# Chunk 0 in the order of the loop, the routing table by scatter, and paired decay products

**Trace summary.** The page is one execution under the profiler, slowest core; times in us unless marked ns, Lnnn a source line. Parts: engine busy times, 40 slices in busy tenths (PEclk is TensorE's granted clock), DMA queues, the critical chain, the costliest instruction groups (busy, mean ns, idle before and its releaser), DMA issues.

```text
span 666.5 us, 19844 instructions
## 1 busy us (share of the span) xinstructions
PE 603.1 (90%) x7922; PEld 505.3 (76%) x7922; DVE 439.1 (66%) x1100; ACT 274.9 (41%) x578; POOL 189.6 (28%) x143
## 2 busy tenths in 40 slices
PE   2987389599999999999999999999999999999795
PEld 2887258478887888788878887888788878887673
DVE  5784866576676758585858485848585868575522
ACT  3665011045443444345343544453435343445331
POOL 3120000203332334142423233233324332432423
PEclk9989569789999999999999999999999999999988
DMA  9967952962332332323141514142414232231422
GB/s 285 295 193 207 228 169 98 333 203 65 58 70 36 68 57 56 56 55 67 29 84 28 88 26 80 28 87 42 80 26 89 42 74 32 39 53 26 64 34 31
DMA packets 61708, 61.30 MB, mean 92 GB/s; under 512 B 6145, under 2 KB 56002, under 8 KB 61474
## 3 DMA queue, kind: packets, MB, share of 16 engines
q1 hardware_dynamic: 48610, 44.90, 24.6%
q0 software_dynamic: 11840, 14.42, 14.9%
q10 hardware_dynamic: 1168, 0.71, 0.4%
HBM read 41.27 MB, written 23.07 MB: 97 GB/s over the span
## 4 chain that ended last, share of the span: by engine, by line
PE 82%; DVE 8%; issue 3%; DMA 2%; ACT 2%; POOL 1%; ACTq 0%; DVEq 0%; POOLq 0%
PE PS L560 11%; PE PS L552 10%; PE LL L438 10%; PE PS L377 9%; PE YB L527 4%; PE PS L393 4%; PE YB L483 4%; PE PS L354 3%; PE PS L371 3%; PE YB L481 3%; PE YB L314 2%; PE YB L508 2%; PE PS L363 2%; PE PS L408 2%; PE YB L512 2%
## 5 line engine op out<-in xcount | busy, mean ns | idle before, releaser
L1408 POOL DMA_INDIRECT out<-ys,dst_row x39 | 66.3, 1699 | 205.4 <-DVE ys L989 162.9
L552 PEld LDWEIGHTS PS<-xsT,w1s 128*128 128x128 f32 x624 | 73.8, 192 | 6.9 <-issue 5.8
L560 PE MATMUL PS<-w,hsT 128*128 x312 | 78.0, 394 | 0.8 <-ACT hsT L1266 0.8
L552 PE MATMUL PS<-xsT,w1s 128*128 128x128 f32 x624 | 78.1, 278 | 0.0
L909 DVE COPY_PREDICATED AP_<-msk,LL 128x256 f32<-128x256 uint32 x96 | 51.2, 533 | 39.2 <-PE LL L438 38.3
L438 PEld LDWEIGHTS LL<-R,K 64*64 64x64 f32 x3072 | 55.0, 137 | 28.7 <-issue 14.2
L438 PE MATMUL LL<-R,K 64*64 64x32 f32 x3072 | 65.8, 224 | 10.7 <-DVE D L927 8.6
L1266 ACT ACTIVATE hsT<-PS,b1c 128x128 f32<-128x128 f32 x156 | 44.4, 367 | 66.8 <-PE PS L552 66.8
L1394 POOL DMA_INDIRECT xs<-xn_d,src_row x39 | 46.2, 1186 | 69.5 <-PE PS L541 61.4
L560 PEld LDWEIGHTS PS<-w,hsT 128*128 128x128 f32 x312 | 58.3, 193 | 9.7 <-issue 1.4
L874 DVE SCALAR_TENSOR_TENSOR mix<-PS,vec,ba 128x256 f32<-128x256 f32 x150 | 65.1, 476 | 0.6 <-issue 0.2
(11 more groups left out here) (167 smaller groups left out, 1098.7 us busy)
## 6 DMA issues: line engine op xcount, KB each, us to landing
w<-in_W SPq DMA_DIRECT2D x16, 512.0 KB, 8.3
cd<-cdh_d SPq DMA_DIRECT2D x32, 160.0 KB, 4.8
cd<-cdl_d SPq DMA_DIRECT2D x32, 160.0 KB, 5.3
b2t<-in_b SPq DMA_DIRECT2D x39, 128.0 KB, 3.1
w<-in_x SPq DMA_DIRECT2D x8, 512.0 KB, 8.8
xn_d<-w SPq DMA_DIRECT2D x8, 512.0 KB
out<-in_x SPq DMA_DIRECT2D x8, 512.0 KB, 10.8
out<-res POOLq DMA_DIRECT2D x16, 256.0 KB, 4.5
```

The lines of the kernel that those rows point to most:

```text
L552: i1 = pe.matmul(FB[:, k * P:(k + 1) * P], w1s[:, cc, k, :], xsT[:, cc, :], start=(cc == 0), stop=(cc == 1))
L560: i1 = pe.matmul(FB[:, 0:C], hsT[:, k, :], w2[:, bass.ds(number[f] * (HC * C) + k * C, C)], start=(k == 0), stop=(k == HC - 1))
L1408: pool.indirect_dma_start(io["out"], bass.IndirectOffsetOnAxis(dst_row[:, f:f + 1], 0), ys[:, f % 2, :], None, compute_op=ALU.add).then_in ...
```

**Starting point.**

| | before |
|---|---|
| time, median of 3 runs | 670.07 us (669.49 to 672.68) |
| profiled execution, its own time | 667.76 us |
| its span | 666.5 us |
| busy share of PE (TensorE) / DVE (VectorE) / ACT (ScalarE) / POOL (GpSimd) | 90% / 66% / 41% / 28% |
| share of the chain of waits: PE / DVE / issue / DMA / ACT | 82% / 8% / 3% / 2% / 2% |

**Computes.**

```python
xn = layernorm(x)
x  = x + attention(xn) + ffn(xn)
# attention: x_last = xn one token back
b_a = x_last - xn;  xx = xn + b_a * miu_x
h   = tanh(xx @ A).reshape(5, B*T, 32)               # the "codes"
miu = einsum('smk,skc->smc', h, Bp) + lam            # five mixtures
w_in, k_in, v_in, r_in, g_in = xn + b_a * miu
w = td_miu + tanh(w_in @ tdA) @ tdB                  # decay
k = k_in @ Wk.T * exp(min(w, 0)); v = v_in @ Wv.T; r = r_in @ Wr.T
g = tanh(g_in @ Wg1) @ Wg2
y = wkv6(r, k, v, w, u)      # per head: y_t = r_t (S + u k_t v_t);  S = S exp(w_t) + k_t v_t
attention = (groupnorm(y) * gamma + beta) * g @ Wo.T
# ffn
probs = softmax(xn @ Wr + br); e = argmax(probs)
ffn   = (relu(xn @ W1[e] + b1[e]) @ W2[e] + b2[e]) * max(probs)
```

**Patch.** The codes of pair 0 are read back from HBM after the seventh round instead of after the eighth, those of pair 1 after the eighth. The front of (0, 0) then stands alone, and its levels run beside the front of (1, 0), in the order of the loop; the first half of the loop has no expert tiles, and the two that it had go to later halves. The list of rows of every tile (row and probability) is no longer multiplied out of one-hot matrices: GpSimd scatters 32 groups of 128 pairs into a table in HBM and reads it back once. The weights of the experts are loaded before that. The two decay products of a unit are split by sequence into pairs that use different columns (down) or rows (up) of TensorE; the second writes both banks, so it waits for the third mixture, and the key product waits for the exponentials of the decay.

```diff
-EACH = [2 + h % 2 for h in range(NU - 2)]
+EACH = [0 if h == 0 else 2 if h > 3 and h % 3 == 1 else 3 for h in range(NU - 2)]
...
-    return 2 * n + u + 1 if c == 0 else 5 * seq(u, c) + n + 1
+    return 5 * seq(u, c) + n + 1
...
-        tw = sb("tw", [TDR, UN])
+        tw = sb("tw", [UB * TDR, P])
...
-        PS = [ctx.enter_context(nc.psum_tensor(f"PS{n}", [P, 512], F32)) for n in range(4)]
+        G2 = ctx.enter_context(nc.psum_tensor("G2", [P, 1024], F32))
+        F2 = ctx.enter_context(nc.psum_tensor("F2", [P, 1024], F32))
         YB = ctx.enter_context(nc.psum_tensor("YB", [P, 1024], F32))
-        G = PS[0:2]
-        FA, FB = PS[2], PS[3]
+        G = [G2[:, 0:512], G2[:, 512:1024]]
+        FA, FB = F2[:, 0:512], F2[:, 512:1024]
...
-            return [FA, FB][USE[name] % 2] if (u, c) == (1, 0) else G[(USE[name] + u) % 2]
+            return G[(USE[name] + u) % 2]
+
+        def both(u, c):
+
+            return G2[:, :].rearrange("p (b n) -> p b n", b=UB)
...
-            def rows_of_tiles(g):
-
-                pe.wait_ge(s["slot"], 7)
-                pe.wait_ge(s["ohp"], g + 1)
-                for t in range(8 * g, 8 * g + 8):
-                    i1 = pe.matmul(Y[:, 0:2 * FT], at_row[:, t, :], at_tile[:, t, :], start=(t == 0), stop=(t == NT - 1))
-                if g == 3:
-                    i1.then_inc(s["inv"])
...
-                    if q > 1:
+                    if q:
                         pe.wait_ge(s["r"], q)
-                        if q == 2:
-                            pe.wait_ge(s["tg"], 1)
-                    elif q:
-                        pe.wait_ge(s["step"], 9)
+                    else:
+                        pe.wait_ge(s["bst"], 1)
+                        pe.wait_ge(s["sc"], NJ - 1)
...
-                    i1 = pe.matmul(bk[0:TDR, 0:UN], tdA[:, cc, :], mixed_in(u, c, 0, cc), start=(cc == 0), stop=(cc == 1))
+                    for b in range(UB):
+                        i1 = pe.matmul(bk[TDR * b:TDR * (b + 1), 0:P], tdA[:, cc, :], mixed_in(u, c, 0, cc)[:, b * P:(b + 1) * P],
+                                       start=(cc == 0), stop=(cc == 1), tile_position=(0, TDR * b))
                 i1.then_inc(s["tA"])
...
             def decay_up(u, c):
                 q = seq(u, c)
                 pe.wait_ge(s["tw"], q + 1)
-                bk = bank(u, c, "d")
+                pe.wait_ge(s["m"], nth(u, c, 2))
+
                 for cc in range(CC):
-                    i1 = pe.matmul(bk[:, cc * UN:(cc + 1) * UN], tdB[:, cc * P:(cc + 1) * P], tw[:, :], start=True, stop=True)
+                    for b in range(UB):
+                        rows = slice(TDR * b, TDR * (b + 1))
+                        i1 = pe.matmul(both(u, c)[:, b, cc * P:(cc + 1) * P], tdB[rows, cc * P:(cc + 1) * P], tw[rows, :],
+                                       start=True, stop=True, tile_position=(TDR * b, 0))
                 i1.then_inc(s["tB"])
...
-                pe.wait_ge(s["m"], nth(u, c, 2))
+                pe.wait_ge(s["d"], q + 1)
...
+                mixed(u, c + 1, 2)
                 if fa is not None:
                     down(fa)
-                mixed(u, c + 1, 2)
                 decay_up(u, c + 1)
                 level(*v, 1)
+                read_out(u, c, 1)
                 key(u, c + 1)
-                read_out(u, c, 1)
                 level(*v, 2)
...
+                    ln_codes(j - 1)
                     ln_logits(j - 1)
-                    ln_codes(j - 1)
+
+            pe.wait_ge(s["w"], 256)
+            mixed(0, 0, 0)
+            mixed(0, 0, 1)
             counts()
-            setup_done(pe)
-
-            pe.wait_ge(s["bst"], 1)
-            pe.wait_ge(s["w"], 240)
-            mixed(0, 0, 0)
-            mixed(1, 0, 0)
-            mixed(0, 0, 1)
-            mixed(1, 0, 1)
             decay_down(0, 0)
-            decay_down(1, 0)
             mixed(0, 0, 2)
             decay_up(0, 0)
-            rows_of_tiles(0)
-            mixed(1, 0, 2)
-            decay_up(1, 0)
             key(0, 0)
-            rows_of_tiles(1)
             mixed(0, 0, 3)
-            key(1, 0)
-            rows_of_tiles(2)
-            mixed(1, 0, 3)
             pe.wait_ge(s["wvc"], 1)
             value(0, 0)
-            rows_of_tiles(3)
             mixed(0, 0, 4)
             receptance(0, 0)
-            pe.wait_ge(s["z_pool"], 4)
+            setup_done(pe)
+            pe.wait_ge(s["step"], 9)
             level(0, 0, 0)
+            mixed(1, 0, 0)
+            gate_down(0, 0)
+            level(0, 0, 1)
+            mixed(1, 0, 1)
+            level(0, 0, 2)
+            decay_down(1, 0)
+            mixed(1, 0, 2)
+            level(0, 0, 3)
+            decay_up(1, 0)
+            level(0, 0, 4)
+            key(1, 0)
+            mixed(1, 0, 3)
+            level(0, 0, 5)
             value(1, 0)
             mixed(1, 0, 4)
-            level(0, 0, 1)
+            level(0, 0, 6)
             receptance(1, 0)
-            gate_down(0, 0)
-            level(0, 0, 2)
+            block(0, 0)
             gate_down(1, 0)
-            level(0, 0, 3)
-            level(0, 0, 4)
-            level(0, 0, 5)
-            level(0, 0, 6)
-            block(0, 0)
             for h in range(NU - 2):
...
             def places_of_tiles():
 
+                dve.tensor_copy(kept_of[:, :, 0], rout[:, ROW:ROW + NT])
+                dve.tensor_copy(kept_of[:, :, 1], prob[:, :]).then_inc(s["ent"])
                 dve.wait_ge(s["slot"], 1)
-                dve.wait_ge(s["xna"], NJ)
                 dve.tensor_scalar(place[:, 0, :], slot[:, :], 7, None, ALU.logical_shift_right).then_inc(s["slot"])
                 dve.tensor_scalar(place[:, 1, :], slot[:, :], P - 1, None, ALU.bitwise_and).then_inc(s["slot"])
                 dve.wait_ge(s["slot"], 3)
                 dve.tensor_copy(placef[:, :, :], place[:, :, :]).then_inc(s["slot"])
                 dve.wait_ge(s["slot"], 4)
-                iota = rout[:, IOTA:IOTA + FT].rearrange("p (o f) -> p o f", o=1).broadcast_to([P, NT, FT])
-                to = at_tile[:, :, 0:FT]
-                dve.tensor_tensor(to, iota, bcast(placef[:, 0, :], FT), ALU.is_equal).then_inc(s["slot"])
-                dve.wait_ge(s["slot"], 5)
-                dve.tensor_tensor(at_tile[:, :, FT:2 * FT], to, bcast(prob[:, :], FT), ALU.mult).then_inc(s["slot"])
-                dve.wait_ge(s["slot"], 6)
-                dve.tensor_tensor(to, to, bcast(rout[:, ROW:ROW + NT], FT), ALU.mult).then_inc(s["slot"])
-
-            def at_rows(g):
-                iota = rout[:, IOTA:IOTA + P].rearrange("p (o n) -> p o n", o=1).broadcast_to([P, 8, P])
-                dve.tensor_tensor(at_row[:, 8 * g:8 * g + 8, :], iota, bcast(placef[:, 1, 8 * g:8 * g + 8], P), ALU.is_equal).then_inc(s["ohp"])
+                dve.scalar_tensor_tensor(entry[:, :], placef[:, 1, :], float(FT), placef[:, 0, :], ALU.mult, ALU.add).then_inc(s["ent"])
 
             def rows_of_tiles():
-                dve.wait_ge(s["inv"], 1)
-                dve.tensor_copy(src_row[:, :], Y[:, 0:FT]).then_inc(s["srow"])
-                dve.scalar_tensor_tensor(spare[:, :], Y[:, 0:FT], 0.0, rout[:, SPARE:SPARE + FT], ALU.is_equal, ALU.mult).then_inc(s["drow"])
+
+                dve.wait_ge(s["back"], 16)
+                dve.tensor_copy(src_row[:, :], of_row[:, :, 0]).then_inc(s["srow"])
+                dve.scalar_tensor_tensor(spare[:, :], of_row[:, :, 0], 0.0, con[:, SPARE:SPARE + 1].broadcast_to([P, FT]), ALU.is_equal, ALU.mult).then_inc(s["drow"])
                 dve.wait_ge(s["drow"], 1)
...
+                if h == 0:
+                    rows_of_tiles()
...
+            mixed(0, 0, 1)
+            added(0, 0, 1)
+            totals_of_tiles()
+            mixed(0, 0, 2)
+            added(0, 0, 2)
+            tiles_of_experts()
+            key(0, 0)
+            mixed(0, 0, 3)
+            added(0, 0, 3)
+            places()
+            slots()
+            places_of_tiles()
+            mixed(0, 0, 4)
+            added(0, 0, 4)
+            dve.wait_ge(s["z_pool"], 3)
+            levels(0, 0, 0)
+            levels(0, 0, 1)
             mixed(1, 0, 0)
             added(1, 0, 0)
-            places_of_tiles()
-            mixed(0, 0, 1)
-            added(0, 0, 1)
-            at_rows(0)
+            levels(0, 0, 2)
             mixed(1, 0, 1)
             added(1, 0, 1)
-            at_rows(1)
-            mixed(0, 0, 2)
-            added(0, 0, 2)
-            key(0, 0)
-            at_rows(2)
+            levels(0, 0, 3)
             mixed(1, 0, 2)
             added(1, 0, 2)
-            mixed(0, 0, 3)
-            added(0, 0, 3)
-            at_rows(3)
+            levels(0, 0, 4)
+            experts_of_tiles()
             key(1, 0)
-            experts_of_tiles()
             mixed(1, 0, 3)
             added(1, 0, 3)
-            dve.wait_ge(s["z_pool"], 4)
-            levels(0, 0, 0)
-            mixed(0, 0, 4)
-            added(0, 0, 4)
-            rows_of_tiles()
```

(181 more changed lines are left out.)

52 lines of the change are left out of this document (17 added, 35 removed).

**After the run.** Faster: a run takes 1.4% less time than it did.

| | before | after |
|---|---|---|
| time, median (range) | 669.78 us (668.58 to 672.68) | 659.68 us (657.05 to 662.62) |
| ratio, with its 95% interval | | 0.9858 (0.9816 to 0.9900) |
| profiled execution, its own time / its span | 667.76 / 666.5 us | 662.62 / 661.3 us |

The kernel is 10.1 us faster; 23 us were forecast. The profiled execution after is the slowest of its four, so its span is only 5.2 us shorter than the one before.

What follows compares the result with a forecast made beforehand. The prediction took TensorE to bound the loop and chains between TensorE, VectorE and ScalarE to bound chunk 0. Its terms, -21 for the start, +8.6 for tiles, -11 for pairing, summed to -23, so 646 us, range 633 to 660.

Steps and rivals of the forecast that it cites:

- The paired decay products: In the loop, products of 1.1 us twice per unit should halve: 1 us in 14 halves, less about 3 us of waits, 11 gained.
- The second half's start at 147 us: End of the loop's first half, held by scatters and reading back: near 147 instead of 168 us, 21 us gained in all.
- The first mixture: In chunk 0, the codes' return ahead of the eighth round's stores puts it at about 72 us, from 78.79.
- The front alone: In chunk 0, without the second unit's front and the one-hot products, it needs 15 to 17 us instead of 33.5.
- the way from R to the loop: Ahead of the loop, first levels beside the second front, some 23 us; the loop begins near 112 instead of 135 us.
- The scatters: 32 on GpSimd, each 1.21 us plus 0.1 to 0.3 of issue, from about 87 to 130 us, reading back until 135.
- The two moved tiles: In the later 13 halves, two expert tiles at 4.3 us each give 8.6 us back, TensorE having no slack there.

**Why the gain was less than half of what was forecast.**

**What made the kernel faster.** The loop starts 14 us earlier. By the traces that is because the first front stands alone and most of the routing has left TensorE and VectorE: from the first mixture to the copy of the first unit's receptance R it is 17.2 us instead of 33.5. No run undoes either, so this cause is read and not tested, and how the two share in it stays open. The third part, reading the first codes back a round earlier, adds little: with that alone undone the kernel took 660.88 us, against 659.68 with the change. R stands 20.0 us earlier; 5.5 us are lost on the way to the loop, where the second front now runs beside the levels, and of the 14 us that are left the first half of the loop gives 3.3 back, so 10.8 us remain where the second half starts. In the profiled execution the rest of the loop gave back another 6.2; over all executions 10.1 us remain of 669.8.

**The paired decay products: the step that failed most.** The forecast was 1 us in each of 14 halves, less 3 us for new waits, 11 us in sum. Measured it was nothing: with pairing alone undone the kernel took 659.52 us, against 659.68. The products did get shorter (from 1.1 to 0.65 or 0.7 us, a factor of 1.6), and a half with three tiles by 0.7 us. The Trainium skill, page "TensorEngine Tiling (Array Packing)", section "Theoretical Speedup", gives up to 2 for a dimension of at most 64; the trace stays below that. But the second product writes both banks and so has to wait for the third mixture. In halves with a first expert tile the tile's down product covers that; in the others TensorE stood still for 1.26 us. The prediction did price a new wait, but the wrong one (the exponentials), and it had no price for the granted clock: in 4 of 16 such halves (the halves of two tiles in the four profiled kernels with that wait) it fell from 2.4 to 1.2 GHz behind the wait, and those halves took 35.3 or 36.9 us instead of 33.7. With the third mixture moved ahead of the first level, the wait shrank to 0.43 or 0.44 us, the clock fell in none of 8 halves of two kernels, and the kernel took 651.69 us. So some 8 us were there, and one order of two operations had hidden them.

The zero is a net of gains and losses. The halves two to thirteen took 418.1 us in the profiled execution without pairs; with pairs they took 412.4 us without a fall of the clock, 414.0 and 414.2 with one, and 418.7 with two. Ahead of them the pairs cost time in chunk 0: in the profiled executions the second half starts at 157.9 us with the change and at 153.3 with pairing alone undone. That the falls hang on the second wait rests on few cases (4 of 16 against 0 of 8, and 0 of 10 in the kernels without pairs, where a wait of 1.17 or 1.18 us stands alone). That the wait itself costs time does not hang on them: with it shrunk each of these halves took 32.7 us, 1.0 less than those with the wait in which no clock fell. Such falls may also be part of the spread of the changed kernel's executions, 657 to 663 us, which is not shown; the profiled one, at 662.6, had two of them, which cost 6.4 us.

**The second half's start at 147 us.** The point was 21 us earlier than before in the forecast, and 10.8 us in the trace (157.9 us). The first mixture was put at 72 us and stood at 75.2. The front alone was put at 15 to 17 us and took 17.2, but the way from R to the loop, with the second front beside the levels, was put at some 23 us and took 28.7, so the loop started at 121 us instead of 112. In chunk 0 nothing covers the second decay product's wait for the third mixture (2.2 us in the first front, 2.3 in the second), and the key products behind it took 3.75 and 3.61 us, twice their usual time. With the third mixture early in the loop and chunk 0 unpaired, the first level followed TensorE's first mixture by 15.0 us, where it takes 18.9 in the changed kernel, and the loop started at 114.6 us. A kernel that kept TensorE busy in the wait ahead of the front entered it at the full clock and still had a key product of 3.47 us there and 660.1 us in all: the waits inside are enough.

The scatters were priced rightly in sum (43.6 us, of 43 assumed) but began at 94.7 instead of 87 us: their entries were written at 92.1 us, behind that front's slow key product, and a subtraction of GpSimd stood ahead of the first of them. As forecast, the power step of the first half waited for them, and TensorE, which waited 6.8 us behind it, went on at the lower clock. With 2 of the 32 scatters the kernel took 656.26 us, and the first half became 2.1 us shorter, not the 5 us that VectorE had waited for GpSimd: the half's own chain, at a lowered clock, was nearly as long. Without pairs in chunk 0 the loop started 6 to 7 us earlier, but its first half took 38 to 39 us, at a granted clock of 0.74 to 0.78. In no run did the second half start before 152.9 us; so the forecast 147 had no price for the first half's own chain at a lowered clock. How long that half would be with a full clock and without scatters was not tried.

**The two moved tiles: mis-sized.** 4.3 us each were assumed from the products' busy time; in the kernel before, a half with three tiles is only 2.2 us longer than one with two (35.3 and 33.1 us), since it is busy about 3.4 us longer (35.3 for 31.9) and without a first tile TensorE waits 1.2 us anyway. Two tiles cost 4.4 us, not 8.6. This error went the other way and hid 4.2 us of the miss.

**The sum.** In the profiled execution: 10.8 gained before the second half; behind it 4.4 lost to the tiles, 6.7 gained by pairs in nine halves of three tiles, 8.4 lost in four halves of two (6.4 of them by the two falls of the clock), and 0.6 gained in the tail. That is the 5.2 us by which its span is shorter. Most of the forecast gain was within reach: with the early third mixture and an unpaired chunk 0 the kernel took 649.48 us, 20.9 us less than the kernel before, measured with it (670.38).

**What to carry to other kernels.**

When a product is made shorter by spreading it over more banks, ask first what else those banks hold at that moment: the new wait is the price, and it must be read separately in the stages where neighbouring work covers it and in those where none does. In an engine that is full, a wait of a microsecond can cost three, as in two halves here (36.9 for 33.7 us), because the clock behind it is part of the price; look at the granted clock of each repetition of a loop, not at the mean. And price work that is moved between repetitions by how much longer a fuller repetition really is, not by its busy time.

**What the runs showed of the hardware.**

The granted clock of TensorE fell to 1.2 GHz in a loop in which it was more than 90% busy, behind two waits of 1.18 and 1.26 us that lie 4.5 us apart (0.91 or 0.95 over the half), in 4 of 16 halves; with the same waits in the 12 others it did not. With waits of 1.18 and 0.44 us it stayed at 1.00 in all eight. The Trainium skill, page "TensorE: Matmul & The Clock Gate", describes such falls for waits on DMA in the section "HAM oscillation — how this bites in real kernels" and for short idle times between groups of products in the section "A second HAM failure mode: psum-queue depth-cycling"; the trace agrees with the latter and shows that they come and go between repetitions of the same work.
